# Attention queries and keys as pairs of 16-bit numbers, with maxima and score pieces cut at the causal border

## The edit

The keys are scaled per head by 2^12 over the head's largest absolute value and split into two fp16 parts, which lie beside each other in `k_d`; x1 is scaled by 2^10 and split in the same way. All four attention operands are fp16 tiles, their loads half as many bytes. The scale comes back as a per-head factor of the exponential, which ScalarE copies first, and the constant of the shift as its bias. The negated maxima become two fp16 rows against rows of 2^15. The smallest piece of columns goes from 256 to 128, so three matmuls of a head lose 128 columns each. In the front the low part of the keys is made by VectorE instead of GpSimd, weight rows get a landing tile of their own (`wr_raw`), and the squares go to PSUM; the matmul that spreads the channel maxima takes fp32r.

```diff
-TOP_LOG2 = 14
+TOP_LOG2 = 12
+X_LOG2 = 10
+ROW_LOG2 = 15
+KEY_MASKED = -1e38
...
-        channel_top, tops = shared.sb("kv_channel_top", [P, 1]), shared.sb("kv_tops", [P, P])
-        all_ones = shared.sb("kv_all_ones", [P, P])
+        channel_top, tops = shared.sb("kv_channel_top", [P, 1]), shared.sb("kv_tops", [P, P], F32R)
+        all_ones = shared.sb("kv_all_ones", [P, P], F32R)
...
+            keys_hi16, keys_lo16 = (t[:, :].bitcast(F16)[:, 0:S] for t in (ck_hi, ck_lo))
...
-        cols = c.sb("pr_cols", [P, 2, D], F32R)
+        cols = c.sb("pr_cols", [P, 2, D], F16)
...
             @block.scalar
-                def rows(m):
-                    act.wait_ge(ck_loaded, 16 * m + 16)
-                    act.wait_ge(ck_hi_stored, 16 * m + 16)
-                    act.activation(ck_hi[:, :], ck_raw, ACT.Copy).then_inc(ck_hi_ready, 1)
+                def weights(n):
+                    act.wait_ge(wr_loaded, 16 * n + 16)
+                    act.wait_ge(ck_lo_ready, n * 2 + 1)
+                    act.wait_ge(ck_hi_stored, 32 * n + 16)
+                    act.activation(ck_hi[:, :], wr_raw[:, :], ACT.Copy).then_inc(ck_hi_ready, 1)
+
+                def keys(t):
+                    act.wait_ge(scale_ready, t + 1)
+                    act.wait_ge(ck_lo_ready, t * 2 + 2)
+                    act.wait_ge(ck_hi_stored, 32 * t + 32)
+                    act.activation(keys_hi16, ck_raw, ACT.Copy, scale=key_scale[:, 0:1]).then_inc(ck_hi_ready, 1)
...
                 def context(t):
-                    rows(t * 2 + 1)
-                    rows(t * 2 + 2)
+                    keys(t)
                     values(t)
+                    weights(t + 1)
...
             @block.vector
+                def keys_lo(t):
+                    dve.wait_ge(ck_hi_ready, t * 2 + 2)
+                    dve.wait_ge(ck_lo_stored, 32 * t + 32)
+                    dve.scalar_tensor_tensor(out=keys_lo16, in0=ck_raw, scalar=key_scale[:, 0:1], in1=keys_hi16,
+                                             op0=ALU.mult, op1=ALU.subtract).then_inc(ck_lo_ready, 1)
...
                     dve.tensor_tensor(odd, rot[:, 2, :], rot[:, 3, :], ALU.add).then_inc(roped, 1)
+                    keys_lo(t)
                     values_lo(t)
...
 def score_pieces(j):
-    first = min(j * P, S - PIECE_MIN)
+    first = j * P
...
 def key_pieces(i):
-    last = max((i + 1) * P, PIECE_MIN)
+    last = (i + 1) * P
...
-        q_split = c.sb("at_q_split", [P, AHEAD, S], F32R)
-        k_twice = c.sb("at_k_twice", [P, AHEAD, S], F32R)
-        q_shift = c.sb("at_q_shift", [P, 2, S], F32R)
-        k_rest = c.sb("at_k_rest", [P, 2, S], F32R)
+        q_split = c.sb("at_q_split", [P, AHEAD, S], F16)
+        k_twice = c.sb("at_k_twice", [P, AHEAD, S], F16)
+        q_shift = c.sb("at_q_shift", [P, 2, S], F16)
+        k_rest = c.sb("at_k_rest", [P, 2, S], F16)
...
                         act.activation(w_full[:, p, at + start:at + last], ps_s[slot % 2][:, start - first:last - first],
-                                       ACT.Exp, scale=DH ** -0.5).then_inc(w_full_ready, 1)
+                                       ACT.Exp, bias=shift[:, 0:1], scale=head_unit[:, u:u + 1]).then_inc(w_full_ready, 1)
...
                 def period(h, before2, before, after, after2, after3):
+                    n, _, u, _, _ = h
+                    act.activation(head_unit[:, u:u + 1], unit_all[:, bass.ds(n, 1)], ACT.Copy).then_inc(unit_copied, 1)
+                    act.wait_ge(unit_copied, n + 1)
                     for p in range(STEPS):
-                        weights(h[0], p)
+                        weights(n, u, p)
...
-                    dve.tensor_scalar(minus_max[:, u, :], ps_t, -1.0, SHIFT, ALU.mult, ALU.add).then_inc(t_read, 1)
+                    dve.tensor_scalar(minus_max[:, u, 0, :], ps_t, -2.0 ** -ROW_LOG2, None, ALU.mult).then_inc(shift_chain, 1)
+                    dve.wait_ge(shift_chain, n + 1)
+                    dve.scalar_tensor_tensor(out=minus_max[:, u, 1, :], in0=ps_t, scalar=-2.0 ** -ROW_LOG2,
+                                             in1=minus_max[:, u, 0, :], op0=ALU.mult, op1=ALU.subtract).then_inc(t_read, 1)
```

More of the change, by code:

```diff
@@ L97, in stage_front @@
 def stage_front(nc, sems, a_all, unit_all, ident, x, x_t, w_in_t, b_in, rope_rows, ctx_t, ctx_v, w_out_t, b_q, b_out, rope_cols,
-                w1, v_t, u_t, k_hi_d, k_lo_d, w_hi_d, w_lo_d, v_parts_d, x1, x1_hi_t, x1_lo_t):
+                w1, v_t, u_t, k_d, w_hi_d, w_lo_d, v_parts_d, x1, x1_hi_t, x1_lo_t):
     with ExitStack() as stage:
@@ L133, in stage_front @@
             acc = c.sb("kv_acc", [P, D])
-            junk = c.sb("kv_junk", [P, D], BF16)
+            wr_raw = c.sb("kv_wr_raw", [P, D])
             cv_parts = c.sb("kv_cv_parts", [P, 2 * TPB, VCOLS], F16)
@@ L139, in stage_front @@
             ps_tops = c.ps("kv_ps_tops", [P, P])
+            ps_junk = c.ps("kv_ps_junk", [P, D])
         c = Ctx(nc, sems, stage)
@@ L143, in stage_front @@
         block_lo = c.sb("pr_xt_lo", [P, 2, C, P], F32R)
-        cols = c.sb("pr_cols", [P, 2, D], F32R)
+        cols = c.sb("pr_cols", [P, 2, D], F16)
         rows = c.sb("pr_rows", [P, 2, D])
+        bo = c.sb("pr_bo", [P, D])
         q_t = c.sb("pr_q_t", [P, C, N])
@@ L150, in stage_front @@
         y_lo = c.sb("pr_y_lo", [P, C, N], F32R)
-        bo = c.sb("pr_bo", [P, D])
         cols_hi, cols_lo = cols[:, 0, :], cols[:, 1, :]
@@ L173, in stage_front @@
         a_ready, a_read = c.sem("kv_a_ready"), c.sem("kv_a_read")
-        ck_loaded, cv_loaded = c.sem("kv_ck_loaded"), c.sem("kv_cv_loaded")
+        ck_loaded, cv_loaded, wr_loaded = c.sem("kv_ck_loaded"), c.sem("kv_cv_loaded"), c.sem("kv_wr_loaded")
         ck_hi_ready, ck_lo_ready = c.sem("kv_ck_hi_ready"), c.sem("kv_ck_lo_ready")
@@ L221, in load_context @@
                 def load_context(t):
-                    sp.wait_ge(ck_lo_ready, t * 2 + 2)
+                    sp.wait_ge(ck_lo_ready, t * 2 + 1)
                     sp.dma_start(ck_raw, ctx_t[bass.ds(t * P, P), :]).then_inc(ck_loaded, 16)
@@ L229, in load_weight_rows, with store_weight_rows, store_keys_hi, store_keys_lo @@
                 def load_weight_rows(n, kind):
[L230 to L244, removed]
+                    if not isinstance(n, int) or n > 0:
+                        sp.wait_ge(ck_lo_ready, n * 2)
+                    raw = wr_raw[:, :].rearrange("p (c r) -> p c r", c=2) if kind == "v" else wr_raw[:, :]
+                    sp.dma_start(raw, weight_rows(kind, n)).then_inc(wr_loaded, 16)
+                def store_weight_rows(n):
+                    sp.wait_ge(ck_hi_ready, n * 2 + 1)
+                    sp.dma_start(w_hi_d[bass.ds(n * P, P), :], ck_hi[:, :].bitcast(F32)).then_inc(ck_hi_stored, 16)
+                    sp.wait_ge(ck_lo_ready, n * 2 + 2)
+                    sp.dma_start(w_lo_d[bass.ds(n * P, P), :], ck_lo[:, :].bitcast(F32)).then_inc(ck_lo_stored, 16)
+                def store_keys_hi(t):
+                    sp.wait_ge(ck_hi_ready, t * 2 + 2)
+                    sp.dma_start(k_d[bass.ds(t * P, P), 0:S], keys_hi16).then_inc(ck_hi_stored, 16)
+                def store_keys_lo(t):
+                    sp.wait_ge(ck_lo_ready, t * 2 + 3)
+                    sp.dma_start(k_d[bass.ds(t * P, P), S:2 * S], keys_lo16).then_inc(ck_lo_stored, 16)
                 def store_values(t):
@@ L252, in begin @@
                     load_context(t)
-                    store_rows(t * 2 + 1, k_hi_d, k_lo_d, t)
                     load_weight_rows(t + 1, kind)
+                    store_keys_hi(t)
+                    store_keys_lo(t)
                 def end(t):
-                    store_rows(t * 2 + 2, w_hi_d, w_lo_d, t + 1)
+                    store_weight_rows(t + 1)
                     store_values(t)
@@ L289, in _ @@
                 load(1, 1)
+                load_weight_rows(0, "q")
                 sp.wait_ge(w_lo_ready, PIECES)
-                load_weight_rows(0, "q")
-                store_rows(0, w_hi_d, w_lo_d, 0)
+                store_weight_rows(0)
                 begin(0, "q")
@@ L307, in _ @@
                     if i == 1:
-                        store_hi(ROWS - 1, k_hi_d, TILES - 1)
+                        store_keys_hi(TILES - 1)
                     if i == 3:
-                        store_lo(ROWS - 1, k_lo_d, TILES - 1)
+                        store_keys_lo(TILES - 1)
                     if i < C - 1:
@@ L327, in _ @@
                 sp.wait_ge(cv_stored, 16 * TILES + 16)
-                sp.dma_start(bo[:, :], b_out.to_broadcast([P, D])).then_inc(bo_loaded, 16)
                 load_angles(1)
                 sp.wait_ge(q_ready, C)
+                sp.dma_start(bo[:, :], b_out.to_broadcast([P, D])).then_inc(bo_loaded, 16)
                 with sp.Fori(1, BLOCKS - 1) as n:
@@ L383, in columns @@
                     act.wait_ge(cols_hi_stored, t * 16 + 16)
-                    act.activation(cols_hi, ps_t[:, :, :].rearrange("p c s -> p (c s)"),
```

(97 more changed lines are left out.)

10 lines of the change are left out of this document (6 added, 4 removed).

## The program it belongs to

```python
# linear attention: one vector per batch, no softmax
Q, K, V = split(x @ W_in.T + b_in); Q, K = rope(Q, 512), rope(K, 512)
A = sum_over_tokens(K / max(|K|, 1e-12) * V)
x = layernorm(2 * x + (A * Q) @ W_out.T + b_out)
# causal attention, 16 heads of 64, queries x, keys = values = the context (no projections)
scores = where(key > query, -inf, q @ k.T * 64 ** -0.5)
x = layernorm(x + softmax(scores) @ v)
# eight low-rank experts, weighted by a softmax over relu(x @ W1 + b1) @ W2 + b2
x = layernorm(x + sum_k alpha_k * U_k @ V_k @ x)
```

## Where the time went without the edit

| | |
|---|---|
| median of three runs | 3154.43 us (3152.01 to 3154.66) |
| profiled execution | 3156.4 us, its span 3154.7 us |
| PE / weight loads busy | 3023.4 us (96%) / 2478.3 us (79%) |
| DVE / ACT / POOL busy | 2008.5 us (64%) / 1055.7 us (33%) / 1276.8 us (40%) |
| granted TensorE clock, mean | 0.981 |
| DMA | 486.26 MB, mean 154 GB/s |

### Its profile

The page is one execution under the profiler, slowest core; times in us unless marked ns, Lnnn a source line. Parts: engine busy times, 40 slices in busy tenths (PEclk is TensorE's granted clock), DMA queues, the critical chain, the costliest instruction groups (busy, mean ns, idle before and its releaser), DMA issues. The chain is left out here.

```text
span 3154.7 us, 56524 instructions
## 1 busy us (share of the span) xinstructions
PE 3023.4 (96%) x19008; PEld 2478.3 (79%) x19008; DVE 2008.5 (64%) x3978; ACT 1055.7 (33%) x1697; POOL 1276.8 (40%) x638
## 2 busy tenths in 40 slices
PE   6999999999999999999699999999969999999997
PEld 4888888887889989989477777777757878878886
DVE  5666666664434434434467777777747888888887
ACT  3222222222212222221088888888850000000000
POOL 2333333332222222222278888888851222222221
PEclk8999999999999999999799999999989999999998
DMA  7666666658333333333577777777882211211210
GB/s 274 223 220 220 217 223 214 229 207 334 126 120 120 126 120 120 127 125 94 157 164 175 179 180 176 178 181 176 191 290 112 68 66 62 71 67 60 73 67 34
DMA packets 271131, 486.26 MB, mean 154 GB/s; under 512 B 85072, under 2 KB 151248, under 8 KB 270800
## 3 DMA queue, kind: packets, MB, share of 16 engines
q1 hardware_dynamic: 194848, 417.73, 43.9%
q10 hardware_dynamic: 71600, 50.87, 5.1%
q0 software_dynamic: 4608, 16.78, 1.4%
HBM read 317.01 MB, written 168.03 MB: 154 GB/s over the span
## 5 line engine op out<-in xcount | busy, mean ns | idle before, releaser
L1038 POOL TENSOR_TENSOR at_w_lo<-at_w_full,at_w_hi 128x1152 f16<-128x1152 f32 x256 | 625.4, 2447 | 158.5 <-ACT at_w_hi L1023 156.6
L1019 ACT ACTIVATE at_w_full<-at_ps_s 128x512 f32<-128x512 f32 (+3 forms) x768 | 358.5, 484 | 151.8 <-PE at_ps_s L1099 125.1
L1072 PE MATMUL at_ps_m<-at_k_twice,at_q_split 128*128 128x512 f32 (+2 forms) x768 | 329.0, 432 | 15.0 <-DMA at_k_twice<-k_hi_d 14.6
L1510 DVE SCALAR_TENSOR_TENSOR ff_vx<-ff_h_x,ff_w 128x1024 bf16<-128x1024 f32 x256 | 315.3, 1232 | 4.5
L1121 PE MATMUL at_ps_o<-at_v_parts,at_w_hi 128*128 128x130 f16 x2304 | 304.5, 221 | 0.0
L1023 ACT ACTIVATE at_w_hi<-at_w_full 128x1152 f16<-128x1152 f32 x256 | 298.1, 1165 | 8.1
L1167 DVE CUSTOM_DVE_ANT_0 at_masked<-at_ps_m,at_mask_q 128x384 bf16<-128x384 f32 (+3 forms) x512 | 261.9, 521 | 53.4 <-PE at_ps_m L1072 31.1
L1119 PE MATMUL at_ps_o<-at_v_parts,at_w_lo 128*128 128x65 f16 x2304 | 285.9, 194 | 2.4 <-POOL at_w_lo L1038 2.4
L1088 PE MATMUL at_ps_s<-at_q_split,at_k_twice 128*128 128x512 f32 (+2 forms) x768 | 278.1, 362 | 3.0 <-ACT at_w_full L1019 2.1
L490 POOL TENSOR_TENSOR kv_ck_lo<-kv_w_raw,kv_ck_hi 128x1024 fp32r<-128x1024 f32 x64 | 155.3, 2427 | 305.7 <-ACT kv_ck_hi L357 230.1
L71 PE MATMUL pr_ps_q<-pr_xt_hi,fr_w_hi 128*128 128x256 f32 x960 | 272.8, 284 | 4.8 <-DMA fr_w_lo<-w_lo_d 3.9
(11 more groups left out here) (172 smaller groups left out, 7686.2 us busy)
## 6 DMA issues: line engine op xcount, KB each, us to landing
fr_xt_raw<-in_x_t SPq DMA_DIRECT2D x64, 512.0 KB, 5.2
at_k_twice<-k_hi_d SPq DMA_DIRECT2D x128, 256.0 KB, 5.3
v_parts_d<-kv_cv_parts SPq DMA_DIRECT2D x32, 520.0 KB, 3.2
at_v_parts<-v_parts_d SPq DMA_DIRECT2D x64, 260.0 KB, 2.7
w_hi_d<-kv_ck_hi SPq DMA_DIRECT2D x32, 512.0 KB, 2.6
w_lo_d<-kv_ck_lo SPq DMA_DIRECT2D x32, 512.0 KB, 2.7
kv_w_raw<-in_ctx_t SPq DMA_DIRECT2D x32, 512.0 KB, 4.6
kv_w_raw<-in_ctx_v SPq DMA_DIRECT2D x32, 512.0 KB, 5.4
```

The costliest lines, as they stand in the source:

```text
L1019: act.activation(w_full[:, p, at + start:at + last], ps_s[slot % 2][:, start - first:last - first], ACT.Exp, scale=DH ** -0.5).then_inc(w_ ...
L1038: pool.tensor_tensor(w_lo[:, p, :], w_full[:, p, :], w_hi[:, p, :], ALU.subtract).then_inc(w_lo_ready, 1)
L1072: mm = pe.matmul(out[:, 0:last - first], q_split[:, a, i * P:(i + 1) * P], k_twice[:, a, first:last], start=True, stop=True)
L1510: dve.scalar_tensor_tensor(out=product, in0=h, scalar=0.0, in1=w2[:, k, :], op0=ALU.max, op1=ALU.mult, accum_out=logits[:, k:k + 1]).then_ ...
```

## Measured

Run time went up by 0.95%.

The changed kernel takes 3182.39 us (3182.25 to 3184.47) beside 3153.22 us (3150.59 to 3154.66) for the kernel before: a ratio of 1.0095, 95% interval 1.0078 to 1.0112, or 29 us more. The forecast was 3102 us, 52 us less than before.

What follows compares the result with a forecast made beforehand. TensorE was taken to bound attention, busy 690.37 of 700 us, with ScalarE and GpSimd right behind. Of 1.36 us a head 0.8 was kept, 64 x 0.8 = 51 us, nothing in the front: 3102 us, 8 in 10 between 3070 and 3138.

Steps and rivals of the forecast that it cites:

- a copy of the head's unit: Attention: ScalarE, at 9.8 us a head, gets this copy; it takes back part of TensorE's gain, with no size of its own.
- VectorE's second row: Attention: VectorE gets a second row of 0.27 us, which takes back part of TensorE's gain.
- the tie between TensorE and ScalarE through the two score banks: Attention: the two score banks tie TensorE to ScalarE's exponentials, which takes back part of the gain; no size of its own.
- the whole reserve: Attention: the part of TensorE's 1.36 us a head not counted as gain; 0.8 us was kept.
- the difference that had been read as the weight load: Attention, score after a 512-column maximum: 0.31 us for 0.21 us of columns; 0.1 us in each of 12 thirds, 1.2 us a head.
- the border pieces: Attention: 3 x 128 columns less a head save TensorE another 0.16 us.
- the shorter load of the first keys: Start of attention: the first loads halve, worth 2 us of the 14.6 us wait.
- a way to a slower kernel in two halves: Key scaling holds TensorE up 2 us in each of 32 front tiles, ScalarE eats attention's gain: about 3215 us; slower 0.05.
- The second half: Attention, in the slower case: ScalarE's extra work eats the gain; no separate size.

## Review

### Why the prediction was wrong

**The main cause.** The kernel is 29 us slower because ScalarE, in attention, takes the head's scale and the constant of the shift as operands with one value per partition, and copies that scale once a head. Taken out one after the other, the two operands are worth 32.5 + 24.3 = 56.8 us and the copy 24.4 us, 81 us together, against 53 us that the rest of the change gains. The stage has 768 exponentials, twelve a head, and each takes 177 to 180 ns longer than with constants in the instruction (593 to 771 ns for 512 columns, 479 to 659 ns for 384). ScalarE's work on a head rose from 9.88 to 11.80 us, so it became the limit of a stage whose head had taken 11.82 us, and a head now takes 12.44 us. Given the same two operands and nothing else of the change, the kernel before went from 3153.9 to 3199.0 us. With the bias taken out the changed kernel went from 3182.4 to 3149.9 us, with the scale one constant for all heads too (which leaves each head's own scale out) to 3125.6 us, and without the copy of that scale to 3101.2 us. How the two operands would do in the changed kernel without the copy was not run.

The Trainium skill states this price: "ScalarE: Activation LUTs", section "What ACT_TABLE_LOAD costs", says that each pointer operand of one value per partition adds about 93 ns to an activation. The traces agree: 771 - 684 = 87 ns for the bias, 684 - 594 = 90 ns for the scale.

**The step that failed.** What the change puts on ScalarE was given as "a copy of the head's unit". The diff also shows the new `bias=` and `scale=` of the exponential, and they were put at nothing, without a reason, though ScalarE had been read as the engine right behind TensorE, 9.8 us of an 11.8 us head. They measured 1.87 us of ScalarE's time a head and 56.8 us of the kernel's. The price could be read in the trace of the kernel before: in the front ScalarE adds a bias of one value per partition to tiles of 256 columns, and that takes 97 ns longer than the exponential of a tile of that size with constants (472 against 375 ns):

```profile
L399 ACT ACTIVATE pr_q_t<-pr_ps_q,pr_bq 128x256 f32<-128x256 f32 x126 | 51.3, 472 | 256.8 <-PE pr_ps_q L73 145.5 <-DVE pr_y_lo L766 111.3
```
```profile
L1019 ACT ACTIVATE at_w_full<-at_ps_s 128x256 f32<-128x256 f32 x178 | 66.8, 375 | 20.9 <-PE at_ps_s L1099 20.9
```

An estimate from these two rows is twelve exponentials of 2 x 0.097 us, 2.3 us more a head, which puts ScalarE at 12.1 us, above the old head.

**The copy was too small.** Of 1.36 us a head that the change was to save TensorE, 0.56 us were held back for the copy, for VectorE's second row and for the tie between TensorE and ScalarE through the two score banks. The copy alone costs 0.38 us a head, 24.4 us in all: 0.19 us for one value and 0.19 us more until its reader starts. The rest already took more than the whole reserve: with the copy and both operands out, a head is 0.71 us shorter, not 0.80.

**The gain on TensorE was right.** The forecast was 1.36 us of TensorE's time a head from shorter weight loads and fewer columns, and 51 us in attention with what others give back taken off. With ScalarE's exponentials as they had been and no copy, all the rest of the change gained 53 us (3153.9 to 3101.2 us). In the traces of these two kernels TensorE's busy time over a head falls by 1.46 us (593.29 us over 203 steps to 552.20 us over 216, four steps a head), the head by 0.71 us, and a 512-column maximum is followed after 0.22 instead of 0.31 us, the difference that had been read as the weight load. Putting the smallest piece back to 256 columns there gave 3107.1 us, so the border pieces are the small part, again as forecast. That the 53 us come so close to the forecast is partly luck: it had counted a copy that this kernel does not have, and about 4 us of the 53 lie in the last stage, where nothing was forecast.

The Trainium skill, "TensorE: Matmul & The Clock Gate", section "Weight-path perf modes — Fast Weight Load (FWL) and DoubleRow", has it that fast loads are on for 128 weights of any type but FP32. The durations of the loads of queries and keys agree: 96 to 98 ns in 16 bits, 188 to 193 ns in 32 bits, each 128x128.

**The front was nearly right.** No change was forecast there. The first maximum starts at 1565.2 us instead of 1564.3: the projections ended some 5 us later (last one started at 1544.8 instead of 1540.1 us) and the shorter load of the first keys gave 4 us back (10.7 us of waiting instead of 14.6; the forecast was 2 us). What made the projections end later was not tried, and part of it may be the difference from one execution to the next: in the trace of the kernel before with the two operands, whose front is unchanged, the last one starts at 1542.6 us. The prediction also named a way to a slower kernel in two halves. The first, the new scaling of the keys holding up TensorE for 2 us in each of 32 front tiles, did not happen: TensorE is busy for 500 of 500 us from 200 to 700 us, where these tiles run, and again from 900 to 1400 us, and the first output projection behind the tiles starts at 827.6 us instead of 826.9. The second half did, that ScalarE's extra work eats the gain in attention, and it was larger than stated there: 81 us against a gain of 53, and not just the gain.

**Where the 26 us of the profiled spans lie.** From the first to the last start of a maximum 785.1 us instead of 754.4 (+30.7); the last stage, from its first matmul to the end, 787.7 instead of 791.9 us (-4.2); the rest is the start and the turn between the stages. Why the last stage is 4 us shorter was not tried; it takes 787.3 to 788.2 us in all six kernels with 16-bit attention operands, and 792.1 us in the 32-bit kernel with the two operands.

### What to carry to other kernels

Read in a diff not only which instructions come and go but what each one's operands become: a constant that turns into a value per partition costs about 90 ns in every activation here, and with tiles of 128 to 512 columns, 278 to 593 ns long, two of them are 30% to 64%. The kernel's own trace can have the price in another stage, as here in the front. Before speeding up the limiting engine, add up the next one's load per unit of work, the change's own additions included; here ScalarE went from 9.9 us to 11.8 us of a head that was to become 11.0 us. A constant factor on softmax weights needs no operand, since the normaliser divides it out: leaving the bias away gave 32.5 us back. Whether a scale that is the same for a whole head is cheaper folded in by another engine was not built; only the time with one constant was measured.

### What the runs showed that was not expected

- The price of the two operands does not depend on the width: 178 ns for 512 columns, 180 for 384, 179 for 256 (554 - 375) and 177 for 128 (455 - 278), in the changed kernel against the kernel before; and 771 ns is found in both the 16-bit and the 32-bit kernel. In a row of exponentials 0.16 us of it are left, as each starts before the one ahead has ended.
- An activation on a single value per partition takes 187 ns, and its reader starts 0.19 us after its end; once a head, it moved the kernel by 24.4 us, as much as the scale operand in all twelve exponentials of a head (24.3 us). That held in a kernel whose ScalarE was idle for 1.6 us of an 11.5 us head: idle time later in a head did not take it up.
- 32-bit score matmuls stream one column a cycle at the granted clock of 1.00 (2.4 GHz), as 16-bit ones do (0.17 us for 384 columns in 32 bits, 0.21 us for 512 in 16). A DMA share of 0.39 instead of 0.78 went with the 16-bit operands; beyond 4 us at the first load of the stage, no run shows what it is worth by itself.
